# Output projection as seven block products with the matrix combinations formed in the stage

### What does this kernel compute?

```python
o = attention(q, k_cache, v_cache, k, v)      # 2048 tokens x (32 heads * 128)
d = o.reshape(2048, 4096) @ Wo.T              # Wo is 512 x 4096; d is 2048 x 512
...
```

### What does the change do?

`l2_out` splits Wo and the heads' outputs into 2 x 2 blocks: the 512 outputs in two halves, the 32 heads in two sets of 16, the tokens by even and odd sequence. Seven products of combined blocks (each 16 steps of depth, all 2 x 512 columns) replace the eight block products, and VectorE and ScalarE combine the products as they end. The token combinations are formed by GpSimd in `l2_attn`, four 128x256 subtractions for each two groups, and stored beside the plain blocks; `s_ao` grows from 4 to 7 blocks. The matrix is no longer kept in SBUF: each step loads one to four 128x256 blocks of it, GpSimd forms the step's combination in place (0 to 3 operations), and both operands are split in the step. Token parts of 2 MB are loaded into the room of the key cache, four buffers, three of them filled ahead in attention. Some buffers of the stages behind move into that room too.

```diff
--- before.py
+++ after.py
@@ -2296,7 +2296,8 @@
     kr = st.slots("kn", 1, None, bufs=[kn0], sems=[kn0_in])
     Nr = st.slots("vn", 2, [P, 4, P], each=4)
     Br = [st.sb(f"B{i}", [P, KV]) for i in range(2)]
-    ao = st.slots("ao", 2, [P, 4, 4, 64])
+    quads = st.slots("quads", 2, [P, 4, 256])
+    combos = st.slots("combos", 1, [P, 4, 256])
     ps_s = [st.ps(f"s{i}", [P, 1024]) for i in range(2)]
     ps_t = [st.ps(f"t{i}", [P, 4, P]) for i in range(2)]
     ps_x = [st.ps(f"x{i}", [P, D]) for i in range(2)]
...
+            def pair_at(k):
+                half, m = divmod(k, NB // 2)
+                return S["ao"][half, m // 2, :, :, m % 2, :]
+
+            def store_combos(k):
+                sp.wait_ge(combined, 4 * k + 4)
+                sp.dma_start(pair_at(k)[:, 3:7, :], combos[k][:, :, :]).then_inc(combos.sem(k), 16)
+
...
-                    half, b = divmod(pv // 4, NB)
                     k = pv // 8
                     sp.wait_ge(o_copied, pv + 1)
-                    sp.dma_start(S["ao"][16 * half:16 * half + 16, :, b // 2 * 64:(b // 2 + 1) * 64].rearrange("h d t -> d h t"),
-                                 ao[k][:, :, :, :].rearrange("p g h t -> p (g h) t")).then_inc(ao.sem(k), 16)
+                    sp.dma_start(pair_at(k)[:, 0:3, :], quads[k][:, 0:3, :]).then_inc(quads.sem(k), 16)
+                if pv is not None and pv % 8 == 2 and pv >= 8:
@@ -2415,9 +2425,16 @@
                         before.clear(sp)
                     if sc == U - 40:
                         chunk_done(sp, 6)
-                        for k in range(2):
-                            sp.dma_start(st0[:, 8 * k:8 * k + 8, :].rearrange("p (k a) n -> p k (a n)", k=2),
-                                         rows_of(A["woT"], 2 * k, 2)).then_inc(S["wo_in"][k], 16)
+                        sp.dma_start(st0[:, :, :].rearrange("p (k a) n -> p k (a n)", k=8),
+                                     A["wo4"][0:8, :, 3, :].rearrange("k p n -> p k n")).then_inc(S["wo_in"], 16)
+                    if sc == U - 5:
+                        sp.wait_ge(pages_v, copied_v(G - 1))
+                        sp.wait_ge(pages_g, copied_g(G - 1))
+                        for q, last in enumerate((NB // 4, 3 * NB // 4, NB // 2)):
+                            for k in (last - 2, last - 1):
+                                sp.wait_ge(*quads.landed(k))
+                            S["parts"].fetch(sp, q)
+            store_combos(G // 2 - 1)
 
...
+            def combine(k):
+                b11, b21, b22, b12 = (quads[k][:, e, :] for e in range(4))
+                t1, t2, t3, t4 = (combos[k][:, e, :] for e in range(4))
+                pool.wait_ge(o_copied, 8 * k + 8)
+                if k:
+                    pool.wait_ge(*combos.landed(k - 1))
+                pool.tensor_tensor(t1, b12, b11, ALU.subtract).then_inc(combined, 1)
+                pool.tensor_tensor(t3, b22, b12, ALU.subtract).then_inc(combined, 1)
+                pool.wait_ge(combined, 4 * k + 1)
+                pool.tensor_tensor(t2, b22, t1, ALU.subtract).then_inc(combined, 1)
+                pool.wait_ge(combined, 4 * k + 3)
+                pool.tensor_tensor(t4, b21, t2, ALU.subtract).then_inc(combined, 1)
 
             values(0)
             pool.wait_ge(tab_in, 16)
...
                     values(g)
+                if hg == 2 and g % 2 and g >= 3:
...
+            combine(G // 2 - 1)
...
                     if pv % 8 == 0 and k >= 2:
-                        act.wait_ge(*ao.landed(k - 2))
-                    act.activation(ao[k][:, hg, :, 32 * (g % 2):32 * (g % 2) + 32],
-                                   ps_x[pv % 2][:, P:256].rearrange("p (h s) -> p h s", h=4), ACT.Copy).then_inc(o_copied, 1)
+                        act.wait_ge(*quads.landed(k - 2))
+                        act.wait_ge(combined, 4 * (k - 1))
+                    act.activation(quads[k][:, (0, 1, 3, 2)[2 * (g % 2) + hg // 2], P * (hg % 2):P * (hg % 2) + P],
+                                   ps_x[pv % 2][:, P:256], ACT.Copy).then_inc(o_copied, 1)
                 if sc is not None:
                     s = str_[sc % 4]
...
+class Parts:
+
+
+
+
+    def __init__(self, S, sems):
+        self.ao, self.sems = S["ao"], sems
+        self.bufs = [S["nc"].alloc_sbuf_tensor_at(f"part{i}", [P, 4096], F32, offset=S["cache_at"] + 16384 * i)[:, :] for i in range(4)]
+        self.keys = []
+        for p in range(7):
+            halves, cols = ((p, h, n) for h in range(2) for n in range(2)), ((p, h, n) for n in range(2) for h in range(2))
+            self.keys += cols if p in (0, 6) else halves
+        self.number = {k: q for q, k in enumerate(self.keys)}
+
+    def fetch(self, sp, q):
+        p, h, n = self.keys[q]
+        c = (0, 1, 4, 3, 5, 2, 6)[p]
+        sp.dma_start(self.bufs[q % 4].rearrange("p (k x) -> p k x", k=8),
+                     self.ao[h, 8 * n:8 * n + 8, :, c].rearrange("k p j x -> p k (j x)")).then_inc(self.sems[q % 4], 16)
+
+    def landed(self, q):
+        return self.sems[q % 4], 16 * (q // 4 + 1)
+
+    def tile(self, q, head):
+        return self.bufs[q % 4].rearrange("p (b h s) -> p b h s", b=16, h=8)[:, :, head, :]
+
...
-
-    w = Weights(st, 2, None, [(*sl(wo, S_, slice(2 * k, 2 * k + 2), S_), rows_of(A["woT"], 2 * k, 2)) for k in range(16)] +
-                [(*ahead.gates, rows_of(A[ahead.src], 0, 4))],
-                bufs=[S["stage"][0][:, 8 * i:8 * i + 8, :].rearrange("p a n -> p (a n)") for i in range(2)], sems=S["wo_in"])
-    a = st.slots("a", 6, [P, D])
-    parts = [st.pair(f"as{i}", [P, D]) for i in range(4)]
-    acc = [[st.ps(f"acc{j}{i}", [P, D]) for i in range(4)] for j in range(2)]
-    o = st.slots("o", 4, [P, D])
+    ahead, parts = S["ahead"], S["parts"]
+    st0 = S["stage"][0]
+    w = Weights(st, 2, None, [(*ahead.gates, rows_of(A[ahead.src], 0, 4))], pooled=False,
+                bufs=[st0[:, 8 * i:8 * i + 8, :].rearrange("p a n -> p (a n)") for i in range(2)])
     blocks = Blocks(st, A, S, w)
-    a_hi, a_lo, out_mm, copied = (st.sem(n) for n in ("a_hi", "a_lo", "out_mm", "copied"))
-    steps = [(cb, k) for cb in range(4) for k in range(32)]
+    head = nc.alloc_sbuf_tensor_at("wr_head", [P, 3072], F32, offset=S["head_at"])
+    early = st0[:, :, :].rearrange("p (k a) n -> p k (a n)", k=8)
...
+    raws = [head[:, 1024 * i:1024 * i + 1024] for i in range(3)] + [st.sb(f"wr{i}", [P, 1024])[:, :] for i in range(NA - 3)]
+    raw_in = [st.sem(f"wr{i}") for i in range(NA)]
+    wp = [st.pair(f"w{i}", [P, 256]) for i in range(4)]
+    bp = [st.pair(f"b{i}", [P, D]) for i in range(6)]
...
+        st.sem(n) for n in ("x_copied", "y_copied", "x_added", "y_added", "joined", "finished"))
+    dr_hi, dr_lo = st.sem("dr_hi"), st.sem("dr_lo")
+    d_sems = [[st.sem(f"d{h}{n}") for n in range(2)] for h in range(2)]
...
+    blocks_of = ((3, 4), (0, 1), (1, 4), (1, 3), (2, 4), (0, 4), (1, 2))
+    sums_of = (0, 0, 2, 1, 1, 3, 0)
+    chain = (X, Y, X, Y, X, Y, X)
+    steps = []
+    for p in range(7):
+        if p in (0, 6):
+            steps += [(p, k, (n,)) for n in range(2) for k in range(16)]
+        else:
+            steps += [(p, k, (0, 1)) for k in range(16)]
     N = len(steps)
...
+    tile_at = list(itertools.accumulate((len(ns) for _, _, ns in steps), initial=0))
+    sums_at = list(itertools.accumulate((sums_of[p] for p, _, _ in steps), initial=0))
+    last_step = {}
...
+    def raw_of(s):
+
+        p, k, _ = steps[s]
+        if s < 8:
+            return early[:, s, :].unsqueeze(1)
+        a, z = blocks_of[p]
+        return raws[(s - 8) % NA][:, 0:256 * (z - a)].rearrange("p (b n) -> p b n", b=z - a)
...
+            def raw(s):
+                if 8 <= s < N:
+                    p, k, _ = steps[s]
+                    if s >= 8 + NA:
+                        sp.wait_ge(w_lo, s - NA + 1)
+                    a, z = blocks_of[p]
+                    sp.dma_start(raw_of(s), A["wo4"][k, :, a:z, :]).then_inc(raw_in[(s - 8) % NA], 16)
...
+            for s in range(8, 8 + NA):
+                raw(s)
+            for k in (uses - 2, uses - 1):
+                sp.wait_ge(*before_q.landed(k))
+            parts.fetch(sp, 3)
+            sp.wait_ge(*before_c.landed(uses - 1))
...
+            for s, (p, k, ns) in enumerate(steps):
+                if s >= 8:
+                    raw(s + NA)
+                for q in range(len(parts.keys) - 4):
+                    if last_step[q] == s:
+                        sp.wait_ge(b_lo, tile_at[s + 1])
+                        parts.fetch(sp, q + 4)
+                if s == 12:
...
+                    store(0, 0)
+                    store(0, 1)
+                if s == N - 40:
                     sp.wait_ge(blocks.lo, 4)
...
         @block.gpsimd
         def _(pool):
-            for k in range(2, 16, 3):
-                w.low(pool, k)
+            for s, (p, k, ns) in enumerate(steps):
+                if sums_of[p]:
+                    r = raw_of(s)
```

(254 more changed lines are left out.)

25 lines of the change are left out of this document (10 added, 15 removed).

### What did one profiled run look like?

How to read it: one execution, slowest core, us unless ns; L and a number is a source line. 1 busy time by engine, 2 the same in 40 slices (tenths; PEclk the granted TensorE clock), 3 DMA queues, 4 the chain that set the end, 5 groups by cost and what they waited for, 6 DMA issues and landing times. The chain is left out here.

```text
span 3390.7 us, 69362 instructions
## 1 busy us (share of the span) xinstructions
PE 3281.0 (97%) x22398; PEld 3026.4 (89%) x22398; DVE 2257.2 (67%) x6132; ACT 1763.5 (52%) x4307; POOL 1338.1 (39%) x2391
## 2 busy tenths in 40 slices
PE   7799999999899999999899999999999999999999
PEld 5688899987778888888899999999999998888878
DVE  6445644445478787788888888878888886323274
ACT  4323322233337788888666666666666665322222
POOL 0231100000017888888566666656666663100002
PEclk9899999999999999999999999999999999999999
DMA  5413422334645555556766666656666675533353
GB/s 207 136 58 71 127 82 80 86 105 144 208 143 184 173 170 175 185 175 207 244 219 221 213 221 220 220 186 216 217 221 219 213 231 189 173 106 102 114 184 103
DMA packets 448050, 571.93 MB, mean 169 GB/s; under 512 B 171657, under 2 KB 330185, under 8 KB 430794
## 3 DMA queue, kind: packets, MB, share of 16 engines
q1 hardware_dynamic: 427978, 429.08, 39.8%
q0 software_dynamic: 19712, 138.42, 11.6%
HBM read 394.60 MB, written 172.75 MB: 167 GB/s over the span
## 5 line engine op out<-in xcount | busy, mean ns | idle before, releaser
L2623 PE MATMUL l2a_x<-l2a_pt,l2a_V 128*128 128x128 f32 x4096 | 542.0, 275 | 0.8 <-DVE l2a_pn L2557 0.8
L2623 PEld LDWEIGHTS l2a_x<-l2a_pt,l2a_V 128*128 128x128 f32 x4096 | 498.6, 192 | 1.1 <-issue 1.1
L2535 DVE CUSTOM_DVE_ANT_0 l2a_sm<-l2a_s,l2a_B 128x544 f32<-128x544 f32 x512 | 370.2, 723 | 153.1 <-PE l2a_s L197 144.7
L2344 POOL CAST l2a_K<-cache 128x256 fp32r x768 | 306.9, 449 | 226.6 <-issue 226.6
L2489 ACT ACTIVATE l2a_p<-l2a_sm,l2a_st 128x544 f32<-128x544 f32 x512 | 379.8, 742 | 25.5 <-DVE l2a_st L2535 25.3
L2344 POOL CAST keys<-cache 128x256 fp32r x750 | 303.2, 451 | 175.2 <-issue 175.2
L2475 ACT ACTIVATE l2a_pt<-l2a_t 128x512 f32<-128x512 f32 x512 | 305.6, 597 | 102.1 <-PE l2a_t L2606 102.0
L2606 PE MATMUL l2a_t<-ident,l2a_p 128*128 128x128 f32 x2048 | 307.4, 273 | 5.2 <-ACT l2a_ao L2482 5.2
L2482 ACT ACTIVATE l2a_ao<-l2a_x 128x128 f32<-128x128 f32 x512 | 142.2, 278 | 279.7 <-PE l2a_x L2624 279.7
L2547 DVE TENSOR_SCALAR l2a_p<-l2a_p,l2a_st 128x512 f32<-128x512 f32 x512 | 270.7, 529 | 18.3
L197 PE MATMUL l2q_pa<-keys,cache 128*128 128x512 f32 (+1 forms) x1024 | 266.6, 342 | 3.4 <-DVE head L143 3.4
(11 more groups left out here) (855 smaller groups left out, 8592.3 us busy)
## 6 DMA issues: line engine op xcount, KB each, us to landing
s_qT<-l2q_qo SPq DMA_DIRECT2D x128, 512.0 KB, 2.8
head<-s_qT SPq DMA_DIRECT2D x64, 512.0 KB, 6.0
l2a_Q<-s_qT SPq DMA_DIRECT2D x64, 512.0 KB, 5.3
s_ao<-l2a_ao SPq DMA_DIRECT2D x64, 512.0 KB, 6.1
l2o_a<-s_ao SPq DMA_DIRECT2D x128, 256.0 KB, 3.0
s_kn<-l2q_ko SPq DMA_DIRECT2D x128, 128.0 KB, 2.9
head<-s_kn SPq DMA_DIRECT2D x32, 512.0 KB, 6.0
wqraw<-in_wqkv SPq DMA_DIRECT2D x32, 384.0 KB, 3.7
```

What stands on the lines that cost most here:

```text
L2344: e.tensor_copy(K[:, j:j + 1, :, :].rearrange("p a z n -> p a (z n)"), Kall[:, bass.ds(v, 1), :, :].rearrange("p a z n -> p a (z n)")).the ...
L2535: dve.tensor_tensor_reduce(out=smr[sc % 2][:, :], in0=ps_s[sc % 2][:, 224:768], in1=Br[g % 2][:, :], scale=-SCALE, scalar=3e38, op0=ALU.ad ...
L2623: pe.matmul(px[:, P:256], V[:, k * D + hg * P:k * D + hg * P + P], pt[:, k, :], start=k == 0, stop=False)
```

### What were the times without the change?

| what | before |
|---|---|
| time, median (range) of 3 | 3390.24 us (3388.87 to 3394.83) |
| profiled execution: time / span | 3392.49 us / 3390.7 us |
| PE busy, share | 3281.0 us, 97% |
| VectorE, ScalarE, GpSimd busy | 67%, 52%, 39% |
| granted TensorE clock, mean | 0.987 of full speed |
| DMA over the span | 571.93 MB, 169 GB/s |
| `l2_out` matmuls (128x512), first to last | 2870.3 to 3220.8 us, 1536 of them |
| GpSimd add of 128x256 f32 in `l2_qkv` | 781 ns mean of 256 |
| GpSimd in attention, from 1720 to 2000 us | busy 173.6 of 280 us |

### Faster or slower?

New time over old: 0.9959, so close to no change.

| | before | after |
|---|---|---|
| median of 8 runs | 3390.97 us | 3377.60 us (3373.14 to 3383.32) |
| ratio | | 0.9959, 95% interval 0.9951 to 0.9968 |
| profiled execution: span | 3390.7 us | 3375.7 us |
| VectorE, GpSimd busy, share | 67%, 39% | 74%, 49% |
| DMA over the span | 571.93 MB | 647.50 MB |

The median fell by 13.4 us. One of the eight runs before took 12285 us; the other seven lie between 3388.87 and 3394.83 us. The projection's second and third product, the first two rows here, answer to the earlier trace rows: TensorE is fed there as before. The third row is the sixth product.

A forecast was written before the change was run, and what follows sets the result against it. The prediction took the projection to be bound by TensorE. It summed 3390 - 43 (fewer matmuls) + 13 (projection's losses) + 2 (attention) = 3362 us, range 3346 to 3394.

The forecast's parts named there:

- 192 matmuls fewer are worth 43 us: Projection: 1344 matmuls where there were 1536, at 0.224 us each on the path that sets the end: 43 us less.
- The projection gives back 13 us: Projection: 13 us lost for loads, first and last products' bank additions and GpSimd's sums together; loads called the tightest.
- a full queue moves some 310 GB/s and the sixth product wants 400: Projection's loads: 97 GB/s at a 0.31 share gives some 310 GB/s; the sixth product may lose 5 to 10 us.
- VectorE needs 1.9 us of a step's 2.7, so it fits: Projection step with both token halves: VectorE about 1.9 us, ScalarE about 1.6 us, within TensorE's 2.7 us.
- 0.6 to 0.8 us for a sum of 256 columns: Projection: GpSimd's estimated time per sum; three in a step of the sixth product come to 2.4 us of 2.7.
- In attention the four GpSimd operations just fit: 2 us: Attention: four added GpSimd operations, about 3.2 us for each two groups, just fit its idle time; 2 us lost.
- The rival: Attention: GpSimd becomes the limit, 0.8 us more for each of 64 pairs, about 3413 us; slower by over 0.2%: 0.13.

### Why was the prediction right in direction and wrong in size?

The change saved 13.4 us (ratio 0.9959, interval 0.9951 to 0.9968) where 28 were forecast. **Main cause: the work and the loads that the change puts beside TensorE gave back about 31 of the 43 us that its fewer matmuls are worth, where 15 were forecast.** 13.3 us went where attention hands over to the projection, 6.5 us in attention's scores, and 10.8 us in the projection.

- *192 matmuls fewer are worth 43 us.* Near: with most of GpSimd's operations in attention and in the projection left out and two of the three early 2 MB loads put behind attention's stores, the kernel took 3354.46 us, 39.7 us under before in the same round.
- *The projection gives back 13 us, by its loads above all: a full queue moves some 310 GB/s and the sixth product wants 400.* The size was near (the projection went from 351.0 to 318.7 us, so 10.8 of 43 were lost), the reason wrong. With all loads kept but at most one GpSimd addition in a step the projection took 306.4 us, 12.3 less, and the DMA moved 380 to 430 GB/s for 18 us on end in that product. The 310 came from one division, 97 GB/s over a DMA share of 0.31, in a stretch of 256 KB transfers; the same division there, 348 over 0.94, gives 370.
- *VectorE needs 1.9 us of a step's 2.7, so it fits.* This step failed inside the projection. The price was that of a split with GpSimd idle, 694 ns; beside GpSimd's sums it was 1083 ns, and a bank addition within SBUF 1221 ns. VectorE was busy for 43.00 of 43 us in the sixth product, TensorE waited 7.7 us for its splits, and did 136 matmuls there, not 191. GpSimd was priced for its own time alone, not for what it takes from VectorE: 0.6 to 0.8 us for a sum of 256 columns, three of them 2.4 us. It took 0.88 to 1.18 us for each of them there, 3.2 us for three, so its own chain was over a step's 2.7 us too.
- *In attention the four GpSimd operations just fit: 2 us.* GpSimd did fit, with 3.4 us for its four operations and time left. The rival, in which GpSimd limits attention at 0.8 us more for each of 64 pairs of groups and the kernel goes to 3413 us, did not come about; the 0.8 us stood there without a working. But VectorE was slowed there too, its scaling of 128x512 from 529 to 579 ns, and the scores took 6.5 us longer. With one GpSimd operation of 4 columns in place of the four, stores unchanged, they took 1221.3 us again (1220.7 before) and the kernel 3370.83 us (ratio to before 0.9938). Whether VectorE's slower operations or GpSimd's later copies cost the 6.5 us stays open.
- *The handover had no term in the sum.* This is the largest miss. Three 2 MB loads were issued ahead of attention's last small transfers on the same queue. A store behind them took 7.71 us to issue, where it takes 0.38, the last new values came late, TensorE stood for 8.39 us, and its granted clock was 0.50 in the 10 us from 2870. Then the last four GpSimd operations ran with TensorE idle, and a projection that starts behind them is some 4 us later (4.3 with them left out). In all 36.1 us passed from the last score to the projection, against 22.8. With the loads put behind the new values TensorE's wait was gone, but the kernel took 3377.42 us, no better (ratio 0.9956): the store that the last combinations wait for was then behind them. With only one of the three loads ahead the way took 25.5 us, and the kernel 3374.09 us (ratio 0.9941), as the later loads cost the projection 4.7 us.

So the step that failed is the sum's term for attention, 2 us, which held nothing for the handover: attention cost 6.5 us and its end 13.3 us, 19.8 us together. The projection's term, 13 us, was near its 10.8 us by luck, as the loads, for which it stood above all, cost nothing that shows, and VectorE's slower operations, which it left out, did.

### What carries over to other kernels?

A sum of durations holds only for engines that don't slow one another: price work moved to GpSimd also by what it does to VectorE's operations beside it, from a stretch where both run. A large prefetch is one more entry in a queue: list what is issued behind it, and ask of each transfer who waits for it; moving the prefetch by a few places may only change who pays. And look at the seam between two stages by itself, since work off the path in the steady state is on it at the end.

### What did the runs show of the hardware?

- A VectorE `tensor_tensor` of 128x512 f32 with both inputs in SBUF: 694 ns alone, 1083 to 1221 ns while GpSimd adds; with an input in PSUM 673 ns beside the same GpSimd work, and 684 ns alone. `tensor_scalar` on SBUF was slower as well with GpSimd's combinations in attention than without: 371 against 304 ns (128x32), 715 against 497 ns (128x544).
- In the sixth product, with at most one GpSimd sum in a step, loads mostly in pieces of 2 to 4 KB ran at 380 to 430 GB/s for 18 us on end, and at 348 GB/s with a DMA share of 0.94 over 43 us, while the engines worked.
- The issue of a DMA on the sync engine, 0.38 us as a rule, took 5.25 to 7.71 us right behind three loads of 2 MB, and held up what this engine had to issue next.
- In the profiled executions the 20 us behind the projection had a granted clock of 0.83 before and 1.00 with the change, and of 0.83 to 0.91 in runs with the change's code there: the clock behind a pause differed from run to run.
